# The residual gate and the second norm's modulation, moved to evictions of transposed tiles

## The diff under test

Output projection now gives the transposed product (channels on partitions). ScalarE evicts it with ga as a per-partition scale, TensorE transposes it back, and VectorE adds it from PSUM to x. The second norm's result is transposed ahead of its modulation; ScalarE applies 1 + cb and sb as scale and bias while it evicts the transposed tile, and TensorE transposes that back to rows, which ScalarE copies for the store of h2. GpSimd copies the batch's ga, sb and cb columns into a small tile. Several steps move, the order of `jobs` changes, and the statistics of the first norm for batches 1 to 7 are taken in the prologue ahead of the first softplus.

```diff
-    mod_dram = nc.dram_tensor("mod_scratch", (BATCH, 6 * D), F32, kind="Internal").ap()
+    mod_dram = nc.dram_tensor("mod_scratch", (BATCH, D), F32, kind="Internal").ap()
...
-        jobs = ([("duT", 2, 4, 0, duT_copied), ("yt", 3, 4, -1, yg_ready), ("o", 0, 2, -1, o_scaled), ("o", 1, 2, -1, o_scaled),
-                 ("hT", 0, 2, 1, hT_copied), ("hT", 1, 2, 1, hT_copied)]
+        jobs = ([("duT", 2, 4, 0, duT_copied), ("yt", 3, 4, -1, yg_ready), ("hT", 0, 2, 1, hT_copied), ("hT", 1, 2, 1, hT_copied),
+                 ("oT", 0, 2, -1, oT_scaled), ("oT", 1, 2, -1, oT_scaled), ("xr", 0, 2, -1, x1_ready), ("xr", 1, 2, -1, x1_ready)]
...
-                + [("duT", 3, 4, 0, duT_copied), ("h2T", 0, 2, -1, h2T_copied), ("h2T", 1, 2, -1, h2T_copied),
+                + [("h2T", 0, 2, -1, h2T_copied), ("h2T", 1, 2, -1, h2T_copied), ("lg", 0, 1, -1, lg_copied),
+                   ("hr", 0, 2, -1, h2_ready), ("hr", 1, 2, -1, h2_ready), ("duT", 3, 4, 0, duT_copied),
                    ("yt", 1, 4, 0, yg_ready), ("proj", 0, 1, 1, proj_copied), ("bt", 0, 1, 1, bt_copied),
-                   ("lg", 0, 1, -1, lg_copied), ("raw", 0, 4, 1, delta_ready), ("duT", 0, 4, 1, duT_copied),
+                   ("raw", 0, 4, 1, delta_ready), ("duT", 0, 4, 1, duT_copied),
...
# GpSimd
-            def residual(p):
-                pool.wait_ge(o_scaled, 2 * (p + 1))
-                xs = x_all[:, bass.ds(TT * p, TT), :]
-                pool.tensor_tensor(xs, xs, xn2[:, :, :], ALU.add).then_inc(x1_ready, 1)
-
-            def norm2_scale(p):
-                pool.wait_ge(xn2_ready, p + 1)
-                pool.tensor_tensor(xn2[:, :, :], xn2[:, :, :], spread(mod_b[:, 2, :], TT), ALU.mult).then_inc(h2_step, 1)
-
-            def norm2_shift(p):
...
-                pool.tensor_tensor(h2[:, :, :], xn2[:, :, :], spread(mod_b[:, 1, :], TT), ALU.add).then_inc(h2_ready, 1)
...
-                        if j == 8:
-                            residual(b - 1)
-                        if j == 12:
+                        if j == 2:
+                            set_now2(b - 1)
+                        if j == 11:
                             norm2_factors(b - 1)
-                        if j == 14:
-                            norm2_scale(b - 1)
-                        if j == 15:
-                            norm2_shift(b - 1)
...
# ScalarE
+            def scale_oT(k, p):
...
+                act.activation(oT[:, k, :], bank("oT", k), ACT.Copy, scale=now2[:, k:k + 1]).then_inc(oT_scaled, 1)
+
+            def modulate_h2T(k, p):
...
+                act.activation(h2T[:, k, :], bank("h2T", k), ACT.Identity, bias=now2[:, KD + k:KD + k + 1],
+                               scale=now2[:, 2 * KD + k:2 * KD + k + 1]).then_inc(h2T_copied, 1)
+
+            def copy_h2(i, p):
...
+                act.activation(h2[:, 2 * i:2 * i + 2, :].rearrange("p a n -> p (a n)"), bank("hr", i), ACT.Copy).then_inc(h2_ready, 1)
...
+                    if has_prev and j == 6:
+                        scale_oT(0, b - 1)
+                        scale_oT(1, b - 1)
...
-                        if j == 16:
-                            silus(b + 1, 1 - par)
+                    if has_prev and j == 15:
+                        modulate_h2T(0, b - 1)
+                        modulate_h2T(1, b - 1)
+                    if has_next and j == 16:
+                        silus(b + 1, 1 - par)
+                    if has_prev and j == 17:
+                        copy_logits(b - 1)
+                        copy_h2(0, b - 1)
+                        copy_h2(1, b - 1)
                     if j == 18:
                         copy_duT(3, b)
-                    if has_prev:
-                        if j == 19:
-                            copy_h2T(0, b - 1)
-                            copy_h2T(1, b - 1)
...
-            act.wait_ge(mod_ps, 1)
-            act.activation(mod_rows, psum[0:BATCH, 0:3, :].rearrange("p a n -> p (a n)"), ACT.Copy).then_inc(mod_copied, 1)
...
             silus(0, 0)
+            norm1_guess(1, 1, BATCH)
             copy_proj(0)
...
# TensorE
+                        if j == 7:
+                            residual_rows(0, b - 1, b)
+                            residual_rows(1, b - 1, b)
...
+                        if j == 15:
+                            transpose_xn2(0, b - 1, b)
+                            transpose_xn2(1, b - 1, b)
+                        if j == 16:
+                            expert_logits(b - 1, b)
+                            h2_rows(0, b - 1, b)
+                            h2_rows(1, b - 1, b)
                     if j == 17:
                         transpose_du(3, b, b)
-                        if has_prev:
-                            transpose_h2(0, b - 1, b)
-                            transpose_h2(1, b - 1, b)
...
# VectorE
+            def residual(i, p):
+                dve.wait_ge(xr_ready, 2 * p + i + 1)
+                xs = x_all[:, bass.ds(TT * p + 2 * i, 2), :]
+                dve.tensor_tensor(xs, bank("xr", i).rearrange("p (a n) -> p a n", a=2), xs, ALU.add).then_inc(x1_ready, 1)
...
-                        if j == 7:
-                            scale_o(0, b - 1)
-                            scale_o(1, b - 1)
-                        if j == 10:
+                        if j == 8:
+                            residual(0, b - 1)
+                            residual(1, b - 1)
+                        if j == 9:
                             norm2_moments(b - 1)
...
+            dve.wait_ge(x_loaded, 16)
+            norm1_moments(1, 1, BATCH)
             copy_bt(0)
             delta_of(0, 0)
             delta_of(1, 0)
-            dve.wait_ge(x_loaded, 16)
-            norm1_moments(1, 1, BATCH)
-            dve.wait_ge(mod_stored, 16)
             batches(dve, body)
```

More of the change, by code:

```diff
@@ L108, in mixer @@
         c_act = sb("c_act", [P, KD, BATCH], F32)
-        mod_b = sb("mod_b", [P, 3, D], F32)
+        ga_cols = sb("ga_cols", [P, 3, KD * BATCH], F32)
+        gb_rows = sb("gb_rows", [BATCH, 3, D], F32)
         stats1 = sb("stats1", [P, NT, 6], F32)
@@ L113, in mixer @@
         tmp1 = sb("tmp1", [P, 4, NT], F32)
-        norm1 = sb("norm1", [P, BATCH, 3 * TT], F32)
-        now1 = sb("now1", [P, 3 * TT], F32)
+        norm1 = sb("norm1", [P, BATCH, 2 * TT + 2 * KD], F32)
+        now1 = sb("now1", [P, 2 * TT + 2 * KD], F32)
+        mods2 = sb("mods2", [P, BATCH, 3 * KD], F32)
+        now2 = sb("now2", [P, 3 * KD], F32)
         stats2 = sb("stats2", [P, TT, 6], F32)
@@ L143, in mixer @@
         yg = sb("yg", [P, CB, SEQ], BF16)
+        oT = sb("oT", [P, KD, SEQ], F32)
         h2 = sb("h2", [P, TT, D], F32)
@@ L170, in mixer @@
          scan_in_ready, decay_ready, scan_done, pool_done, summed, y_copied, yt_ready, yg_ready,
-         o_ready, o_scaled, x1_ready, stats2_passed, stats2_step, moments2_ready, guess2_step, guess2_ready, factor2_step, factors2_ready,
-         xn2_ready, h2_step, h2_ready, h2_stored, h2T_ready, h2T_copied, lg_ready, lg_copied) = (S[n] for n in names.split())
+         oT_ready, oT_scaled, xr_ready, x1_ready, now2_ready, stats2_passed, stats2_step, moments2_ready, guess2_step, guess2_ready, factor2_step, factors2_ready,
+         xn2_ready, hr_ready, h2_ready, h2_stored, h2T_ready, h2T_copied, lg_ready, lg_copied) = (S[n] for n in names.split())
         c_loaded = [sem(f"c_loaded{q}") for q in range(4)]
         b_loaded = [sem(f"b_loaded{q}") for q in range(NHALF)]
-        jobs = ([("duT", 2, 4, 0, duT_copied), ("yt", 3, 4, -1, yg_ready), ("o", 0, 2, -1, o_scaled), ("o", 1, 2, -1, o_scaled),
-                 ("hT", 0, 2, 1, hT_copied), ("hT", 1, 2, 1, hT_copied)]
+        jobs = ([("duT", 2, 4, 0, duT_copied), ("yt", 3, 4, -1, yg_ready), ("hT", 0, 2, 1, hT_copied), ("hT", 1, 2, 1, hT_copied),
+                 ("oT", 0, 2, -1, oT_scaled), ("oT", 1, 2, -1, oT_scaled), ("xr", 0, 2, -1, x1_ready), ("xr", 1, 2, -1, x1_ready)]
                 + [("xin", i, 4, 1, xin_copied) for i in range(4)] + [("z", i, 4, 1, z_copied) for i in range(4)]
@@ L232, in _ @@
             sp.dma_start(x_all[:, TT:NT, :], x_tiles[:, TT:NT, :]).then_inc(x_loaded, 16)
[L234 to L238, removed]
             def store_c(p):
@@ L266, in store_h2 @@
             def store_h2(p):
-                sp.wait_ge(h2_ready, p + 1)
+                sp.wait_ge(h2_ready, 2 * (p + 1))
                 sp.dma_start(h2_dram[bass.ds(p * SEQ, SEQ), :].rearrange("(n p) d -> p n d", p=P), h2[:, :, :]) \
@@ L286, in _ @@
             sp.dma_start(diag_dram, b_diag[:, :, :, :, :].rearrange("p h k t n -> p (h k t n)")).then_inc(image_ready, 16)
-            sp.wait_ge(mod_ready, 1)
-            sp.dma_start(mod_dram, mod_rows).then_inc(mod_stored, 16)
+            sp.wait_ge(gb_ready, 1)
+            sp.dma_start(mod_dram, gb_rows[:, 0, :]).then_inc(mod_stored, 16)
             sp.wait_ge(mod_stored, 16)
-            load_mod_b(0)
             sp.wait_ge(image_ready, 16)
@@ L335, in set_now, with set_now2 @@
```

(175 more changed lines are left out.)

24 lines of the change are left out of this document (7 added, 17 removed).

## What the kernel has to compute

```python
mod = (_silu(L0_c) @ L0_wmod).reshape(L0_c.shape[0], 6, 1, -1)
sa, ca, ga, sb, cb, gb = (mod[:, 0], mod[:, 1], mod[:, 2], mod[:, 3], mod[:, 4], mod[:, 5])
ga = (2 * (ga >= 0) - 1) * jnp.maximum(jnp.abs(ga), 0.25)
gb = (2 * (gb >= 0) - 1) * jnp.maximum(jnp.abs(gb), 0.25)
h = _layernorm(x) * (1 + ca) + sa
x = x + ga * state_space_mixer(h)      # 512 channels x 16 states, a scan over 512 tokens
h = _layernorm(x) * (1 + cb) + sb
x = x + gb * top4_of_64_experts(h)
```

## Baseline

| | |
|---|---|
| time, median of 3 runs | 1368.22 us (1368.13 to 1369.07) |
| profiled execution: its time, its span | 1369.68 us, 1367.9 us |
| busy over the span: PE, DVE, ACT, POOL | 851.5, 933.6, 832.9, 1012.1 us |
| 256 x 2 scans (L907, DVE) | 580.2 us |
| 256 products with C (L373, POOL) | 541.0 us |
| last work of the mixer | 797.8 us after the span's start |

### Profiler output for the unedited kernel

How to read it: one execution, slowest core, us unless ns; L and a number is a source line. 1 busy time by engine, 2 the same in 40 slices (tenths; PEclk the granted TensorE clock), 3 DMA queues, 4 the chain that set the end, 5 groups by cost and what they waited for, 6 DMA issues and landing times. The chain is left out here.

```text
span 1367.9 us, 24815 instructions
## 1 busy us (share of the span) xinstructions
PE 851.5 (62%) x6997; PEld 666.1 (49%) x7044; DVE 933.6 (68%) x1493; ACT 832.9 (61%) x1601; POOL 1012.1 (74%) x812
## 2 busy tenths in 40 slices
PE   5277777877877778777767412479989887600000
PEld 2165666766666567665656310147767674400000
DVE  2388998989989798899898557963333332145555
ACT  3678898897888978979866210467777765400000
POOL 2197999999999999999999610027777775377776
PEclk8689999999999999999999955559999999955555
DMA  8412406116043060330610078017767679844444
GB/s 274 77 48 2 125 1 100 54 28 127 1 34 120 26 115 15 29 124 1 105 49 28 1 233 274 0 38 203 202 192 200 189 185 134 133 146 124 129 130 116
DMA packets 156935, 140.53 MB, mean 103 GB/s; under 512 B 78058, under 2 KB 132779, under 8 KB 156595
## 3 DMA queue, kind: packets, MB, share of 16 engines
q1 hardware_dynamic: 141490, 97.46, 27.5%
q0 software_dynamic: 15360, 41.96, 14.7%
HBM read 103.28 MB, written 36.09 MB: 102 GB/s over the span
## 5 line engine op out<-in xcount | busy, mean ns | idle before, releaser
L907 DVE TENSOR_TENSOR_SCAN state<-decay,psum 128x512 f32<-128x512 f32 x512 | 580.2, 1199 | 41.3 <-PE psum L723 36.4
L373 POOL TENSOR_TENSOR state<-state,c_all 128x1024 f32<-128x1024 f32 x256 | 541.0, 2138 | 41.1 <-DVE state L907 39.2
L529 ACT ACTIVATE decay<-delta,a_neg 128x512 f32<-128x512 bf16 x512 | 337.6, 714 | 65.9 <-DVE state L907 60.3
L723 PE MATMUL psum<-ident_f,state 128*128 128x128 f32 x2048 | 287.4, 287 | 25.4 <-ACT y_tok L537 16.5
L711 PE MATMUL psum<-b_diag,duT 128*128 128x128 bf16 x2048 | 168.6, 229 | 148.0 <-DVE state L907 135.6
L723 PEld LDWEIGHTS psum<-ident_f,state 128*128 128x128 f32 x2048 | 236.9, 149 | 29.5 <-ACT y_tok L537 18.0
L1304 POOL DMA_INDIRECT xg<-h_scratch,index x192 | 188.7, 983 | 58.7 <-issue 30.6
L711 PEld LDWEIGHTS psum<-b_diag,duT 128*128 128x128 bf16 x2048 | 128.7, 102 | 200.7 <-DVE state L907 178.2
L1321 DVE COPY w_buf<-weights_sb 128x512 f32 x192 | 86.1, 456 | 192.1 <-PE psum L1370 178.9
L1422 POOL DMA_INDIRECT y_gathered<-y_scratch,slot_index x128 | 125.0, 976 | 53.2 <-issue 31.7
L1363 PE MATMUL psum<-xT,w_buf 128*128 128x128 f32 x768 | 121.7, 282 | 0.0
(11 more groups left out here) (163 smaller groups left out, 1101.8 us busy)
## 6 DMA issues: line engine op xcount, KB each, us to landing
y_scratch<-yb SPq DMA_DIRECT2D x192, 128.0 KB
b_diag<-diag_scratch SPq DMA_DIRECT2D x64, 256.0 KB, 5.1
c_all<-c_scratch SPq DMA_DIRECT2D x32, 512.0 KB, 4.8
weights_sb<-in_keys SPq DMA_DIRECT2D x4, 2048.0 KB, 18.0
weights_sb<-in_values SPq DMA_DIRECT2D x4, 2048.0 KB, 18.1
h_scratch<-h SPq DMA_DIRECT2D x8, 512.0 KB, 3.3
out_dram<-res SPq DMA_DIRECT2D x32, 128.0 KB, 2.4
x_all<-in_x SPq DMA_DIRECT2D x1, 3584.0 KB, 15.2
```

The lines of the kernel that those rows point to most:

```text
L373: pool.tensor_tensor(st, st, c_all[:, 2 * g:2 * g + 2, :], ALU.mult).then_inc(pool_done, 1)
L529: ins = act.activation(decay[:, j % DA_RING, i, :], delta[:, c, :], ACT.Exp, scale=a_neg[:, c, n:n + 1])
L723: ins = pe.matmul(y_ps[:, tt * P:(tt + 1) * P], state[:, j % H_RING, i, tt * P:(tt + 1) * P], ident_f[:, :], start=(g == 0 and i == 0 and ...
L907: ins = dve.tensor_tensor_scan(state[:, j % H_RING, i, :], decay[:, j % DA_RING, i, :], scan_in[:, j % 2, i:2 * SEQ:2], 0.0, ALU.mult, ALU ...
```

## On the chip

New time over old: 1.0138, so slower.

| | before | after |
|---|---|---|
| time, median | 1368.64 us (4 runs, 1368.13 to 1370.23) | 1388.79 us (4 runs, 1385.90 to 1391.53) |
| ratio | | 1.0138, 95% interval 1.0118 to 1.0157 |
| profiled execution: time, span | 1369.68, 1367.9 us | 1388.19, 1386.5 us |

The account below looks back on a forecast made before the run. The prediction took GpSimd as busiest (83.3 of 88 us per batch), but VectorE's longest wait as ending after ScalarE's y_tok copy. Middle batches +7, start -8, last batch -4, tail +1 us gave -4 us: 1364 us, range 1346 to 1381 us.

Parts of the forecast that it names:

- the net of 1.2 us more for a middle batch, 7 us over six: Middle batches of the scan stage: a later y_tok copy less VectorE waits removed, 1.2 us longer each, +7 us over six.
- GpSimd is busiest, but freeing it will not pay 7 us a batch: Scan stage: 7.1 us per batch leaves GpSimd, but VectorE's longest wait, 3.68 us, ends after ScalarE's y_tok copy and TensorE's sum.
- The copy of y_tok, and the scan behind it, come 3.0 us later: Around a middle batch's Silus: added ScalarE evictions and logits and h2 copies delay its y_tok copy and next scan 3.0 us.
- the prediction's strongest way to slower: At the Silus: ScalarE also waits for transposes, TensorE for the logits copy; stall grows 5 instead of 3 us, 1376 us total.
- A shorter GpSimd queue removes 1.8 us a batch of VectorE's small waits: Middle batches, away from the longest wait: less GpSimd work removes about 1.8 us of VectorE's small waits per batch.
- The same price for all six batches: Six middle batches: one net of 1.2 us longer was applied to them all, +7 us together.
- Start and first batch, -8 us: Before and in the first batch: 11 us of norm-1 statistics leave the place ahead of the first scan; about -8 us.
- Last batch -4, tail +1 us: Last batch, without Silu, drains GpSimd's backlog: -4 us; tail loses 4.7 us of GpSimd passes, gains transposes, copies, store: +1 us.

## Afterwards

### Why the prediction was wrong

It forecast 1364 us, 4 us faster; the kernel took 1388.8 us, 20 us slower. The step that failed is the net of 1.2 us more for a middle batch, 7 us over six: these batches took 30.7 us more in the trace. **Main cause: in the stretch of a batch from the first convolution eviction to the first scan behind the Silus (ScalarE's two large activations, with a table load on either side), ScalarE was already busy for 21.94 of 22.07 us, and the change puts 2.9 us of evictions and 0.8 us of waiting into it. The stretch grew to 26.4 us, 25.9 us over the six middle batches.** Two runs bear it out from both sides. With the second norm's transposes, evictions and copies moved behind the Silus, and nothing removed, the kernel took 1369.0 us (ratio to the kernel before 1.0009, 0.9998 to 1.0020), and 22.7 of the 25.9 us came back. With 2.07 us of ScalarE work whose result nobody reads added to the kernel before in that stretch, and nothing else, it lost 12 to 20 us. What decides is when ScalarE copies y_tok, that is, finished sums out of their bank: the sums that the next scan needs wait for that. From the start of the stretch to this copy it took 20.1 us in every middle batch of the kernel before, also with GpSimd relieved and with the work behind the Silus. With the 2.07 us added it took 22.05 us, and in the changed kernel 23.55 to 23.71.

Point by point:

- *GpSimd is busiest, but freeing it will not pay 7 us a batch, since the longest wait ends with ScalarE's copy of y_tok.* Right. The kernel before without two of GpSimd's passes per batch (4.7 us) gained 1.6 us (ratio 0.9988, 0.9976 to 1.0000); its trace has 4.9 us of gain in the tail and none in the batches.
- *The copy of y_tok, and the scan behind it, come 3.0 us later.* The right mechanism, undersized: 3.5 us to the copy, 4.3 us to the scan. The prediction kept the wait for the transposes out of the sum (0.82 us) and had no term for TensorE's clock. TensorE stood 5.04 us, its granted clock was then 0.50 from 675 to 681 us, the lower of its two levels (1.2 and 2.4 GHz), and the sum that releases the scan took 1.97 us in place of 1.23. This was the prediction's strongest way to slower, a stall grown by 5 us for 1376 us in all. It nearly happened (4.3 us), and the other terms of the batch failed as well.
- *A shorter GpSimd queue removes 1.8 us a batch of VectorE's small waits.* This step failed most: it stood against the 3.0 us and made the net a harmless 1.2. Outside the stretch around the Silus, the four batches without a branch back got 1.8 us shorter together, 0.45 each, and VectorE's idle time in them fell only from 13.2 to 11.9 us. Of its waits only those for GpSimd's residual sum ended with GpSimd, 2.3 us over six batches, and they went; most others ended with TensorE, and relief of GpSimd did not shorten them: with two of its passes left out of the kernel before, the four took 267.0 us, 265.0 with them. The two with a branch back got longer. So 10.8 us were forecast off the six batches there, and 4.9 us came on: a miss of 15.7 us, against 7.9 us at the stall.
- *The same price for all six batches.* Failed for the two that begin with the loop's branch back: the stretches that hold it, from the scan behind the Silus to the next batch's first convolution eviction, grew by 6.7 us together. With the loop of the changed kernel written out they were 9.0 us shorter, 65.95 and 65.88 in place of 69.96 and 70.88 us. Why the gap at the branch is longer than in the kernel before (5.4 against 3.25 us into batch 5) is open, and so is how much of it the change caused. Together the two stretches took 134 us in the kernel before, 137 to 139 in three small variants of it, and 141 to 143 in three kernels with the change, one trace each.
- *Start and first batch, -8 us.* -5.6 us. The first scan came 9.9 us earlier, but the first product waited for the C rows by DMA, and the ring of four states let VectorE run ahead no farther. With the early statistics alone the kernel before gained 2.7 us (ratio 0.9980, 0.9965 to 0.9995).
- *Last batch -4, tail +1 us.* -2.9 and 0.0 us. The two GpSimd passes saved in the tail were indeed given back by the transposes to rows, the copies and the store.

What was not in the sum: the stages behind the mixer, untouched but for one DMA, took 3.6 us less in the trace of the changed kernel. That this comes from the change is not shown. Over all the traces they took 565.8 to 569.6 us in the four kernels with the change and 567.0 to 572.9 in the four without, and the two groups overlap.

### What to carry to other kernels

Busy time per batch does not say which engine sets it: cut the batch at its longest wait and look at who is busy without a gap from the last event that fixes the start to the one that ends the wait. Here that was ScalarE, 21.94 of 22.07 us, with 14 us free in the rest of the batch; work moved from a busier engine must go to that rest, as moving the same evictions behind the Silus showed (20 us back). Relief of an engine that only follows was worth nothing here: 4.7 us less on GpSimd in each batch did not make the batches shorter.

### What the runs showed of the hardware

A taken branch back cost TensorE microseconds. At the start of batches 3 and 5 of the changed kernel TensorE idled up to 5.4 us with no semaphore to wait for, and its next matmuls took 1.03 and 1.92 us in place of 0.62 and 1.04; with the loop written out both went, 9.0 us for two branches in the trace. The length of the gap varied: 2.4 and 3.3 us in the kernel before, 5.3 and 6.5 us with the second norm's work behind the Silus. The Trainium skill, page "Runtime: NRT & Kernel Launch", section "Instruction fetch mechanics", says that a taken branch to a target outside the prefetched pages must fetch it by DMA before execution goes on. The traces agree: such a gap between TensorE's matmuls stood only at the branch and went with it. The profile's list of DMA queues has instruction packets too, 84 in the changed kernel and 78 with the loop written out; that TensorE waited for any of them is not shown.
